# The second layer's channel mask moves from x to the weights, and its weight copies from VectorE to GpSimd

### What does this kernel compute?

```python
x = x + layer0(x, ...)                                     # attention, (64, 32, 512)
def layer1(x, session_ids, channel_counts, seq_lens, W_sess, b_sess, W2, b2):
    cmask = (arange(32)[None, :] < channel_counts[:, None])
    xm = x * cmask[:, :, None]
    h = einsum('bct,bch->bht', xm, W_sess[session_ids]) + b_sess[session_ids][:, :, None]
    h = gelu(h, approximate=False)
    out = einsum('bht,hs->bst', h, W2) + b2[None, :, None]
    return out * (arange(512)[None, :] < seq_lens[:, None])[:, None, :]
x = x + layer1(x, ...)
```

### Which lines change?

The channel mask of all tiles is multiplied into WS at once, on VectorE, and the hidden products read X1 itself. The copies into WB are GpSimd's. The mask, the multiplication and the first copies stand ahead of VectorE's last sum of layer 0 in program order, and the transpose of the gathered biases stands ahead of the last output product on TensorE.

```diff
-        XM = VF[:, 2048:3072].rearrange("p (i n) -> p i n", i=2)
 ...
+            # gpsimd, after the last gathers
+            pool.wait_ge(e_b, 16)
+            pool.wait_ge(f_zero, 2)
+            def l1_weights(t, par, first):
+                if not first:
+                    pool.wait_ge(f_h, t * 2 - 2)
+                    pool.sem_inc(g_step, 1)
+                for b in range(BT):
+                    half, odd = divmod(b, 2)
+                    last = nc.gpsimd.tensor_copy(WB[b * S:(b + 1) * S, par, half, odd * HID1:(odd + 1) * HID1],
+                                                 WS[b * S:(b + 1) * S, t, 0:HID1])
+                last.then_inc(f_wb, 1)
+            for t in range(NT):
+                l1_weights(t, t % 2, t < 2)
 ...
             # vector
             def after(T):
 ...
                 otl(T, -1, 0)
-                add(T - 1)
 ...
             link(nc.vector.tensor_scalar(CM, CHANI, TOK[:, 0:1], None, ALU.is_gt))
             link(nc.vector.tensor_copy(SEQ, SEQI))
             dve.wait_ge(e_w, NT * 16)
-            def l1_in(t, k, group, first):
-                par = k % 2
-                if not first:
-                    dve.wait_ge(f_h, t * 2 - 2)
-                for b in range(BT):
-                    half, odd = divmod(b, 2)
-                    nc.vector.tensor_copy(WB[b * S:(b + 1) * S, par, half, odd * HID1:(odd + 1) * HID1],
-                                          WS[b * S:(b + 1) * S, bass.ds(t, 1), 0:HID1].rearrange("p a n -> p (a n)"))
-                dve.wait_ge(e_x[k], group * 16 + 16)
-                nc.vector.tensor_scalar(XM[:, par, :], X1[:, k, :], CM[:, bass.ds(t, 1)], None, ALU.mult).then_inc(f_xm, 1)
+            link(nc.vector.tensor_tensor(WS[:, :, 0:HID1], WS[:, :, 0:HID1], CM.unsqueeze(2).to_broadcast([P, NT, HID1]), ALU.mult))
+            dve.sem_inc(f_zero, 1)
+            add(NP * NT - 1)
 ...
             for t in range(4):
-                l1_in(t + 2, (t + 2) % 4, (t + 2) // 4, False)
                 l1_out(t, t, t < 2)
 ...
             # tensor
             def after(T):
 ...
+                pe.wait_ge(e_b, 16)
+                turn(pF[0][0:B, 0:HID1], BSR, IDENT[0:B, 0:B]).then_inc(f_bt, 1)
                 op(T - 1, 1, 0, 3 * QH)
 ...
-            pe.wait_ge(e_b, 16)
-            turn(pF[0][0:B, 0:HID1], BSR, IDENT[0:B, 0:B]).then_inc(f_bt, 1)
-            def l1_hidden(t, par, first):
-                pe.wait_ge(f_xm, t + 1)
+            def l1_hidden(t, k, group, first):
+                par = k % 2
+                pe.wait_ge(f_wb, t + 1)
+                pe.wait_ge(e_x[k], group * 16 + 16)
                 if not first:
                     pe.wait_ge(f_gelu, t * 2 - 2)
                 for half in range(2):
                     rows = slice(half * HID1, (half + 1) * HID1)
-                    mm(pH[par][half], WB[rows, par, half, :], XM[rows, par, :], start=True, stop=True).then_inc(f_h, 1)
+                    mm(pH[par][half], WB[rows, par, half, :], X1[rows, k, :], start=True, stop=True).then_inc(f_h, 1)
```

More of the change, by code:

```diff
@@ L190, in cond_resid_kernel @@
         e_out = [sem(f"e_out{i}") for i in range(2)]
-        f_zero, f_idx, f_bt, f_bs, f_xm, f_h, f_gelu, f_y, f_yb, f_m, f_z = (
-            sem("f_" + n) for n in ("zero", "idx", "bt", "bs", "xm", "h", "gelu", "y", "yb", "m", "z"))
+        f_zero, f_idx, f_bt, f_bs, f_wb, f_h, f_gelu, f_y, f_yb, f_m, f_z = (
+            sem("f_" + n) for n in ("zero", "idx", "bt", "bs", "wb", "h", "gelu", "y", "yb", "m", "z"))
         block = ctx.enter_context(nc.Block())
@@ L1226, in l1_out @@
                 nc.vector.tensor_tensor(Z[:, par, :], Y[:, par, :], X1[:, k, :], ALU.add).then_inc(f_z, 1)
-            for t in range(2):
-                l1_in(t, t, 0, True)
             for t in range(4):
-                l1_in(t + 2, (t + 2) % 4, (t + 2) // 4, False)
                 l1_out(t, t, t < 2)
-            with dve.Fori(1, NT // 4 - 1) as i:
+            with dve.Fori(1, NT // 4) as i:
                 for k in range(4):
-                    l1_in(i * 4 + (k + 2), (k + 2) % 4, i + (k + 2) // 4, False)
                     l1_out(i * 4 + k, k, False)
[L1238 to L1241, removed]
         @block.tensor
@@ L1436, in l1_sources @@
                 last.then_inc(f_y, 1)
-            l1_hidden(0, 0, True)
+            l1_hidden(0, 0, 0, True)
             for t in range(4):
-                l1_hidden(t + 1, (t + 1) % 2, t == 0)
+                l1_hidden(t + 1, (t + 1) % 4, (t + 1) // 4, t == 0)
                 l1_sources(t, t % 2, t < 2)
@@ L1444, in _ @@
                 for k in range(4):
-                    l1_hidden(i * 4 + (k + 1), (k + 1) % 2, False)
+                    l1_hidden(i * 4 + (k + 1), (k + 1) % 4, i + (k + 1) // 4, False)
                     l1_sources(i * 4 + k, k % 2, False)
@@ L1448, in _ @@
                 if k < 3:
-                    l1_hidden(NT - 4 + (k + 1), (k + 1) % 2, False)
+                    l1_hidden(NT - 4 + (k + 1), k + 1, NT // 4 - 1, False)
                 l1_sources(NT - 4 + k, k % 2, False)
```

### Where does the old version spend its time?

How to read it: one execution, slowest core, us unless ns; L and a number is a source line. 1 busy time by engine, 2 the same in 40 slices (tenths; PEclk the granted TensorE clock), 3 DMA queues, 4 the chain that set the end, 5 groups by cost and what they waited for, 6 DMA issues and landing times.

```text
span 2385.1 us, 59477 instructions
## 1 busy us (share of the span) xinstructions
PE 2294.8 (96%) x15361; PEld 2067.9 (87%) x15361; DVE 1743.4 (73%) x5982; ACT 1287.4 (54%) x2984; POOL 1102.3 (46%) x1335
## 2 busy tenths in 40 slices
PE   4799999999999999999999999999999999999996
PEld 3789999998989999999898999999898999999981
DVE  7677777777777777777777777777777777777767
ACT  4455555555555555555555555555555555555545
POOL 2445445445445444544544544544645544544450
PEclk7899999999999999999999999999999999999999
DMA  8777777778877777777877777777878767777753
GB/s 271 222 205 227 215 221 215 210 214 239 237 236 219 214 214 215 221 220 227 239 234 215 220 209 215 222 221 214 237 241 231 213 203 209 204 204 203 205 161 128
DMA packets 723842, 516.80 MB, mean 217 GB/s; under 512 B 82400, under 2 KB 648816, under 8 KB 723696
## 3 DMA queue, kind: packets, MB, share of 16 engines
q1 hardware_dynamic: 538176, 310.38, 44.9%
q0 software_dynamic: 37408, 134.78, 18.7%
q10 hardware_dynamic: 148112, 70.06, 10.5%
HBM read 475.59 MB, written 39.32 MB: 216 GB/s over the span
## 4 chain that ended last, share of the span: by engine, by line
PE 85%; DVE 5%; SPq 4%; issue 2%; ACT 2%; ACTq 1%; DMA 1%; POOL 0%; DVEq 0%; POOLq 0%
PE pF L1256 33%; PE pO L1348 18%; PE pS L1256 15%; PE pPT L1329 9%; PE pO L1349 4%; PE pQ L1301 3%; SPq L357 2%; PE pPN L1330 2%; DVE PB L978 1%; ACT PB L759 1%; ACTq L357 1%; DVE QU L1023 1%; SPq L353 0%; DVE QU L1012 0%; SPq L369 0%
## 5 line engine op out<-in xcount | busy, mean ns | idle before, releaser
L759 ACT ACTIVATE PB<-PB,BIAS 128x544 f32<-128x544 f32 x512 | 384.1, 750 | 646.1 <-DVE BIAS L978 645.6
L978 DVE CUSTOM_DVE_ANT_0 PB<-pS,MASK 128x544 f32<-128x544 f32 x512 | 369.8, 722 | 304.3 <-PE pS L1256 300.1
L1348 PEld LDWEIGHTS pO<-PTS,VV 128*128 128x128 f32 x4096 | 526.3, 192 | 75.1 <-DVE OTL L966 44.1
L1348 PE MATMUL pO<-PTS,VV 128*128 128x128 f32 x4096 | 547.1, 277 | 31.0 <-DVE OTL L966 30.3
L618 POOL DMA_INDIRECT VV<-in_vc,IDXC x256 | 263.6, 1030 | 568.1 <-PE pO L1349 356.4
L1256 PE MATMUL pS<-KK,QTH 128*128 128x288 f32 (+1 forms) x2048 | 458.3, 313 | 3.3 <-DMA KK<-kd 1.6
L639 POOL TENSOR_TENSOR RSTD<-RV,EXPO 128x4 f32<-128x4 f32 (+1 forms) x192 | 181.2, 944 | 449.4 <-DVE RV L1016 449.4
L1256 PE MATMUL pF<-WH,XH 128*128 128x512 f32 x768 | 315.5, 411 | 22.0 <-DVE WL L966 12.6
L1329 PE MATMUL pPT<-IDENT,PB 128*128 128x128 f32 x2048 | 333.7, 286 | 2.3 <-DVE PB L993 2.3
L651 POOL TENSOR_TENSOR QU<-QU,TAB 128x512 f32<-128x512 f32 (+1 forms) x192 | 266.2, 1387 | 136.1 <-DVE QU L1023 136.0
L1256 PEld LDWEIGHTS pS<-KK,QTH 128*128 128x128 f32 x2048 | 323.5, 192 | 4.3 <-issue 4.0
(11 more groups left out here) (110 smaller groups left out, 4003.8 us busy)
## 6 DMA issues: line engine op xcount, KB each, us to landing
KK<-kd SPq DMA_DIRECT2D x3080, 64.0 KB
KK<-kd ACTq DMA_DIRECT2D x1016, 64.0 KB
accd<-ACC SPq DMA_DIRECT2D x64, 256.0 KB, 3.4
XR<-in_xT SPq DMA_DIRECT2D x63, 256.0 KB, 3.3
kd<-KOUT SPq DMA_DIRECT2D x25, 512.0 KB, 3.3
ACC<-accd SPq DMA_DIRECT2D x48, 256.0 KB
STAGE<-in_wqkv SPq DMA_DIRECT2D x13, 512.0 KB
KIN<-in_kT SPq DMA_DIRECT2D x25, 256.0 KB, 4.4
```

The source lines that it names most:

```text
L759: nc.scalar.activation(PB[:, u % 2, :], PB[:, u % 2, :], ACT.Exp, bias=BIAS[:, u:u + 1], scale=-1.0, accum_out=RSUM[:, u:u + 1]).then_inc( ...
L978: nc.vector.tensor_tensor_reduce(out=PB[:, u % 2, :], in0=pSC, in1=MASK[:, u // 2 % 2, :], scale=SCALE, scalar=3e38, op0=ALU.add, op1=ALU.min,
L1348: mm(pO[:, 0:P], VV[:, b, k, hk * D:(hk + 1) * D], PTS[:, u % 2, k, :], start=(k == 0), stop=False)
```

### How long did it take before?

| what | number |
|---|---|
| time, median of 3 | 2389.66 us (2388.34 to 2392.62) |
| the profiled execution | 2386.95 us, span 2385.1 us |
| busy TensorE, VectorE, ScalarE, GpSimd | 96%, 73%, 54%, 46% of the span |
| layer 1: hidden products of a tile (L1426) | 1.13 us |
| two gelus (L929) | 1.26 us |
| source products (L1435) | 1.08 us |
| bias (L938) | 0.69 us |
| time mask (L1220) and sum (L1226) | 0.75 and 0.69 us |
| GpSimd TENSOR_TENSOR on 128x4 (L639), mean | 0.94 us |

### What was expected?

VectorE was taken to bound the second layer, the reload of x after the change; some 4 us from the tiles and about 2.5 us from the start, together 6.5 to 7 us, gave 2382.5 us, range 2378 to 2387.

### What happened to the run time?

Change in run time: -0.22%.

The changed kernel takes 2384.08 us, median of 13 runs (2381.48 to 2387.81), against 2389.16 us before (13 runs, 2386.44 to 2392.62). The ratio is 0.9978, 95% interval 0.9970 to 0.9986: about 5.1 us less, where 7 were predicted. The profiled execution took 2383.58 us, with a span of 2381.7 us.

What follows compares the result with a forecast made beforehand.

Steps and rivals of the forecast that it cites:

- The start: Between layer 0's last output-sum matmul and the first hidden product: masking and copies done during that sum, about 2.5 us go.
- the move of the bias transpose: On TensorE, ahead of layer 1: the transpose of the bias only changes places; no gain claimed.
- What paces the tiles: Layer 1's tile loop: sum, reload of x (3.6 us), hidden product four tiles on; about 2.8 us a tile.
- VectorE as the limit before: Layer 1 before the change: VectorE's four steps, 2.67 us plus gaps, bound the tile of 3.06 us.
- the tiles' term: Layer 1's sixteen tiles: some 4 us saved by the faster tile loop.
- in the first tiles the four preloaded buffers allow about 2.3 us: First tiles of layer 1: x is already loaded in four buffers, so a tile takes about 2.3 us.
- The fear: Layer 1: GpSimd's small copies at 0.94 us each bound it at 3.8 us a tile, about 2403 us; slower 0.06.
- The upside: Layer 1's tiles: if x arrives earlier than thought, TensorE's 2.25 us a tile would give 11 us.

### Why was the prediction nearly right, and where it was not?

**The cause of the gain.** The kernel became 5.1 us faster, 2389.16 to 2384.08 us, by two things of about equal size: the preparation of the second layer left the path ahead of its first product, and the mask on x left VectorE's part of the loop over the tiles, so that the tiles come faster until the reload of x holds them. The reload is the load of a later tile's x into one of the four buffers, issued only after the sum of the tile that held it. In the two traces, from the end of the last subtraction of layer 0's attention output to the end, 61.89 us became 57.36: 2.4 of these 4.5 us ahead of the first hidden product (8.45 to 6.02), 2.1 in the tiles (50.98 to 48.88).

**The start: right.** The prediction took 2.5 us off the gap between layer 0's last output matmul and the first hidden product, and called the move of the bias transpose neutral. Measured: 2.4 us. It is VectorE's order that does it: with layer 0's last sum put ahead of the mask again and nothing else altered, the stretch from that last subtraction to the first hidden product took 9.80 us, even more than before the change, and the time was 2385.83 us.

**What paces the tiles: right.** The prediction named the loop from a tile's sum through the reload of its x buffer to the hidden product four tiles on, with 3.6 us from the end of the sum, and a pace of about 2.8 us a tile. The trace shows 3.66 us (sum over at 2356.00, product at 2359.66; 3.4 to 3.9 us for tiles 7 to 15) and 2.84 us a tile from tile 4 on, against 3.03 before. With a buffer for every x, so that no load waits for a sum, the tiles came every 2.07 us and the time was 2375.26 us, 8.1 us below the same kernel with four buffers (both with the loops written out). That shows that the reload paces the tiles of the changed kernel. That the pace agrees to 0.04 us is in part luck: it holds stretches of a lower TensorE clock, and without them two variants with the same loop came at 2.68 and 2.71 us.

**VectorE as the limit before: only in part.** The prediction took VectorE to be the bound, with four steps of 2.67 us in a tile of 3.06. It was not full: in the trace of before it is idle 8.4 us in all ahead of its time mask, nearly all of it for ScalarE's bias. What set the pace is the order of its steps. The chain that ended last (from the last instruction back, at each step to what released it) goes from one tile's sum over the next copies and mask on x, both on VectorE, to a hidden product, its gelus, a bias, and the time mask and sum two tiles on. In the timeline of before, up to the sum at 2369.03:

```profile
2362.90 0.69 DVE L1226 TENSOR_TENSOR VV<-PB,VV 128x512 f32<-128x512 f32 x1
...
2363.51 0.78 DVE L1211 COPY QU<-QU 32x64 f32 x4
...
2364.92 0.69 PE L1426 MATMUL pPT<-VV,QU 64*128 64x512 f32 x1 [1.22 <-DVE VV L1214]
...
2367.33 0.69 ACT L938 ACTIVATE PB<-pQ,QU 128x512 f32<-128x512 f32 x1
...
2368.16 0.75 DVE L1220 SCALAR_TENSOR_TENSOR PB<-QU,PB 128x512 f32<-128x512 f32 x1 [0.62 <-ACT PB L938]
```

From sum to sum that is 6.13 us for two tiles. With the mask on the weights and the copies still on VectorE the same turn took 5.63 us (sums at 2360.74 and 2366.37), about the 0.49 us of the mask on x less. The reload was close behind already before the change: three of the masks on x waited for it, up to 0.25 us each.

**The size of the tiles' term: wrong.** The step that failed is "in the first tiles the four preloaded buffers allow about 2.3 us" a tile and "some 4 us" from the loop; 2.1 us were measured. (The sum is loose in itself: sixteen tiles at 2.8 instead of 3.06 us give 4.2 us, and four of them at 2.3 would make it about 6.) The first four tiles gain little, 0.2 us in one trace and 0.9 in the other. Tile 0's sum is over 7.15 us after the first hidden product (2330.36 to 2337.51), since the gelus first load their table, 1.28 us, and the reload adds its 3.6; so tile 4 can't start before about 10.8 us, however fast tiles 1 to 3 are. It started after 11.53 us, in a second trace after 10.82, against 11.74 before the change. The preloaded buffers hide the loads of four tiles, but not the turn of the loop that starts with the first of them. From tile 4 to tile 15 the gain was 2.1 us, eleven times 3.03 minus 2.84 (1.4 us in the second trace). A part of what the first tiles gained is TensorE's clock: before the change tile 0's sum was over 7.71 us after the first hidden product, with a granted clock of 0.83 from 2330 to 2340 us, and after it 7.15 us, with 1.00. So of the 7 us that were predicted the start came in full and the tiles' part at half.

**A further part, seen but not isolated.** In both traces of the changed kernel TensorE's granted clock fell within the tiles (0.88 from 2335 to 2345 us, in the other 0.83 from 2345 to 2365), once behind an idle 2.48 us and once behind 1.84 us of waiting for x, and matmul groups of 1.08 us took up to 1.97. An idle stretch alone does not decide it: one of 2.32 us, with the loops written out, was followed by groups of 1.08 us as before. Three variants with four reloaded buffers too (layer 0's last sum put ahead of the mask, loops written out, copies on VectorE), in whose traces the clock stayed at 1.00 from 2345 us on, needed 46.2 to 47.5 us for the tiles instead of 48.9, so the clock may hold 1 to 3 us of the missing gain in these traces. As these variants differ in other things too, that is not shown, and the median times do not show it: 2383.33 us with the loops written out against 2384.08 and 2384.91, with intervals that overlap.

**The copies on GpSimd: as predicted, but of no use.** The fear was that GpSimd's small copies cost 0.94 us each and bound the layer at 3.8 us a tile. (The 0.94 us is a mean over two shapes, 1.05 us for 128 instructions of 128x4 and 0.74 us for 64 of 128x2; and 3.8 for 3.06 us over sixteen tiles would give about 2401 us, not 2403.) The copies took a mean of 0.325 us, at most 2.0 us for four. With all of them doubled GpSimd was busy without a break at 3.15 us a tile and became the limit; the tiles took 1.25 us longer than in the changed kernel. With the copies back on VectorE, mask on the weights as changed, the time was 2384.62 us (ratio 0.9983 to before, 0.9974 to 0.9992), not to be told from the change (2384.91 us in that comparison). What the tiles needed was the mask's move: they took 47.09 us there against 50.98 before, though VectorE's copies were again what most hidden products waited for.

**The upside: too small.** The prediction priced an x that arrives in time at 11 us, from TensorE's 2.25 us a tile; its own figures, 3.06 less 2.25 over sixteen tiles, would give 13 us in the tiles alone. With x not reloaded the kernel is 13.5 us below before (medians 2375.26 and 2388.74 in that comparison), and the tiles took 37.63 us against 50.98. The pace was 2.07 us, as the source products start 1.06 us behind the hidden ones and do not wait out their 1.13.

### What carries over to other kernels?

An engine can pace a loop by the order of its steps without being full; then what counts is which of its steps stand on the chain from one turn to the next. When work leaves that chain, work out the loop that closes next: here consumer's end, store issue, load, and producer, over the number of buffers. A preloaded pool does not speed up its first turn: tile n can't start before tile 0 is finished and its buffer filled again. And a preparation that depends on nothing in the last step belongs ahead of it in program order on an engine that would idle; here that one order was worth about as much as the work taken out of the loop (2.4 and 2.1 us).

### What did the hardware show that was not expected?

GpSimd's copies of 32x64 floats took 0.226 us at least and 0.781 at most. Four took 1.05 us where VectorE was idle, and 2.00 us from 2366.05 us on, with VectorE's time mask (2365.83) and sum (2366.71) under way; VectorE's own steps kept their 0.751 and 0.692 us means. In the timeline of the changed kernel:

```profile
2343.43 1.05 POOL L742 COPY QU<-QU 32x64 f32<-32x64 f32 x4 [3.07 <-PE pS L1429]
...
2365.83 0.75 DVE L1228 SCALAR_TENSOR_TENSOR PB<-QU,PB 128x512 f32<-128x512 f32 x1 [1.45 <-ACT PB L955]
...
2366.05 2.00 POOL L742 COPY QU<-QU 32x64 f32<-32x64 f32 x4 [0.75 <-PE pS L1429]
...
2366.71 0.69 DVE L1234 TENSOR_TENSOR VV<-PB,VV 128x512 f32<-128x512 f32 x1
```

The Trainium skill (SBUF — State Buffer, section "Who interferes with whom") states that a VectorE instruction with two SBUF inputs contends with a GpSimd instruction that reads SBUF, and that such contention is an exclusive lock. The copies' 2.00 against 1.05 us agree with that for GpSimd; VectorE's two instructions took no longer than before the change, when GpSimd made no copies (0.751 and 0.692 us too).
